# A graph-transformer layer on one core: transfers in two parts, a shorter sort, one more x buffer, and work moved between engines

### Which function is being tuned?

```python
xn = _layernorm(x)
h = relu(xn @ W1 + b1) @ W2 + b2                  # graph network
gnn = h + segment_sum(h[dst], src, 6250)          # 100,000 edges
hm = layernorm(xn) * g + b; k, q, v = split(hm @ kqv_w + kqv_b)
kp, qp = prm_exp(k, w), prm_exp(q, w)             # 256 features
y = (qp @ (v.T @ kp).T) / (qp @ kp.sum(0) + eps)
y = v + y @ proj_w + proj_b
y = y + gelu(layernorm(y) @ mlp_w1 + mlp_b1) @ mlp_w2 + mlp_b2
x = x + gnn + y
# feed-forward on a 2 x 2 Haar transform of the rows
ll = (a + b + c + d) * 0.5 of layernorm(x); ll_up = interp(ll, 512)
ll_new = gelu(ll_up @ fc1_w.T + fc1_b) @ fc2_w.T + fc2_b
x = x + haar_inverse(ll_new, lh, hl, hh)
```

### Which lines change?

- Every transfer of 125 partitions to or from a row tensor, of the edge lists and of the accumulator's rows is issued as two: partitions 0 to 111, and 112 to 124.
- The sort's last level stops before its last eight stages. The keys are transposed once more and read in that order; a maximum over each column block replaces the read of its last key. The stages of the last steps are dealt anew, and one transposition instead of ten comes late in its step.
- In the stages that follow a transposition, ScalarE copies half of the keys from PSUM to SBUF; VectorE did so before.
- The MLP pass has four x buffers instead of three, and two loads of that pass are issued in the second pass. The graph network's second weights and the last ones of the feed-forward block are loaded and split later in the pass.
- The product of the value matrix takes the sums `hk` as a high and a low half in the one-pass format (three products instead of two with 4-byte operands).
- In the last stage ScalarE scales the second tile's rows for the pooling (`xn4`), and GpSimd adds delta to the second tile, which VectorE did for both. GpSimd's order in a step is now: gathers, roots of the next pair, the add.

```diff
+            def move_rows(out, in_, done):
+
+                sp.dma_start(out[0:EVEN], in_[0:EVEN]).then_inc(done, 16)
+                sp.dma_start(out[EVEN:P], in_[EVEN:P]).then_inc(done, 16)
...
-SORT = [(level, bit) for level in range(1, 18) for bit in reversed(range(level))]
+SORT = [(level, bit) for level in range(1, 18) for bit in reversed(range(level)) if level < 17 or bit >= 8]
...
-             (2, 5), (4, 3), (2, 3), (2, 3), (3, 2), (2, 5), (9, 0), (3, 4), (1, 4), (3, 2), (3, 4))
+             (2, 5), (4, 3), (2, 3), (2, 3), (3, 2), (2, 5), (6, 0), (3, 3), (4, 3), (6, 0), (0, 0))
...
-TURNED_LATE = (6, 11, 12, 13, 15, 16, 17, 19, 20, 21)
+TURNED_LATE = (19,)
...
+            def lower_keys(part):
+
+                i = turned_part(part)
+                if i is not None:
+                    act.wait_ge(sort_tr, turns_before(i) + 2)
+                    act.copy(span_half(keys[i % 2], 0, low_span(i)), span_half(turn_bank[:, :], 0, low_span(i))).then_inc(keys_ok, 1)
...
-                    dve.wait_ge(sort_tr, (level - 10) * 2 + (bit == 6) + 2)
+                    dve.wait_ge(sort_tr, turns_before(i) + 2)
+                    dve.wait_ge(keys_ok, turns_before(i) + 2)
                     b_at = turn_bank[:, :]
-                    sort_op(dve.tensor_copy(half(a_at, 0, lo), half(b_at, 0, lo)))
-                    dve.wait_ge(sort_ok, sort_n[0] + 1)
...
-                    for h in (0, 1):
-                        pe.matmul(bk, w2_values[h][:, k, c * 128:(c + 1) * 128], hk[:, k, :],
-                                  start=k == 0 and h == 0, stop=False)
+                    high, low = (w2_values[h][:, k, c * 128:(c + 1) * 128].bitcast(F32R) for h in (0, 1))
+                    pe.matmul(bk, high, hk_high[k].bitcast(F32R), start=k == 0, stop=False)
+                    pe.matmul(bk, high, hk_low[k].bitcast(F32R), start=False, stop=False)
+                    pe.matmul(bk, low, hk_high[k].bitcast(F32R), start=False, stop=False)
...
             for i, bk in ((0, BC), (1, BD)):
-                dve.tensor_copy(hk[:, 2 * i:2 * i + 2, :].rearrange("p a b -> p (a b)"), bk[:, :])
+                seq(dve.tensor_copy(W2_HIGH[:, i * D:(i + 1) * D].bitcast(F32R), bk[:, :]))
+                for k in (2 * i, 2 * i + 1):
+                    dve.tensor_tensor(hk_low[k].bitcast(F32R), bk[:, (k % 2) * M:(k % 2 + 1) * M], hk_high[k], ALU.subtract)
...
-        z3 = [x3[:, 0], x3[:, 1], z_first[2]]
+        z3 = [x3[:, 0], x3[:, 1], z_first[2], z_first[0]]
...
+            def odd_rows(t):
+
+                pool.wait_ge(dl, t.u + 2)
+                pool.wait_ge(xu, t.u + 2)
+                o = z_of(t)[0:P, 1].rearrange("p (c m) -> p c m", m=2)
+                pool.tensor_tensor(o, o, dlt[0:P].unsqueeze(2).to_broadcast([P, HL, 2]), ALU.add).then_inc(o_ok, 1)
+
             steps = each_step(0)
             for a in range(STEPS):
                 gathers(units_before(BEFORE_MLP + sum(MLP[:a])) + RING)
-            gathers(units_before(BEFORE_LAST - JOIN) + RING)
+            gathers(units_before(BEFORE_LAST - spread(JOIN, 3)[2]) + RING)
             roots(steps[0])
-            for b in range(STEPS - 1):
+            roots(steps[1])
+            for b in range(STEPS):
                 gathers(units_before(BEFORE_LAST + sum(LAST[:b])) + RING)
-                roots(steps[b + 1])
-            gathers(UNITS)
+                if 0 < b and b + 1 < STEPS:
+                    roots(steps[b + 1])
+                odd_rows(steps[b])
...
+            def scaled_half(t):
+                act.wait_ge(rs_ok, t.u + 2)
+                act.wait_ge(llr, t.u + 1)
+                act.activation(xn4[0:P], x1_of(t, 1), ACT.Copy, scale=rs[0:P, t.s, 1:2]).then_inc(xn_ok, 1)
...
                 copy_llT(steps[b])
                 if 0 < b and b + 2 < STEPS:
                     copy_accT(steps[b + 2])
+                if b + 1 < STEPS:
+                    scaled_half(steps[b + 1])
                 tail_gelus(steps[b])
...
                 dve.wait_ge(xu, t.u + 2)
-                for m in (0, 1):
-                    o = z_of(t)[0:P, m].rearrange("p (c m) -> p c m", m=2)
-                    mm = dve.tensor_tensor(o, o, dlt[0:P].unsqueeze(2).to_broadcast([P, HL, 2]), ALU.add)
-                mm.then_inc(o_ok, 1)
+                o = z_of(t)[0:P, 0].rearrange("p (c m) -> p c m", m=2)
+                dve.tensor_tensor(o, o, dlt[0:P].unsqueeze(2).to_broadcast([P, HL, 2]), ALU.add).then_inc(o_ok, 1)
```

More of the change, by code:

```diff
@@ L8 @@
                               mybir.dt.int32)
-ALU, ACT = mybir.AluOpType, mybir.ActivationFunctionType
+ALU, ACT, AXIS = mybir.AluOpType, mybir.ActivationFunctionType, mybir.AxisListType
 N, D, E = 6250, 512, 100000
@@ L23 @@
 RING = 3 * BP
+EVEN, ROWS = 112, 2 * 16
 DST_BITS, SRC_BITS = 13, 13
@@ L33 @@
 assert PAIRS % BP == 0 and EDGE_ROWS * EDGE_COLS == E
-SORT = [(level, bit) for level in range(1, 18) for bit in reversed(range(level))]
+SORT = [(level, bit) for level in range(1, 18) for bit in reversed(range(level)) if level < 17 or bit >= 8]
 def sort_ops(i):
-    return sum((4 if bit == level - 1 and level < 17 else 2) + turned(k) for k, (level, bit) in enumerate(SORT[:i]))
+    return sum(4 if bit == level - 1 and level < 17 else 2 for level, bit in SORT[:i])
 def columns(i):
@@ L76, with turned_part, turns_before, low_span @@
 SORT_PARTS = sort_schedule()
+def turned_part(part):
+    if part < len(SORT_PARTS) and SORT_PARTS[part][0] < SORT_PARTS[part][1] and turned(SORT_PARTS[part][0]):
+        return SORT_PARTS[part][0]
+def turns_before(i):
+    return sum(turned(k) for k in range(i))
+def low_span(i):
+    level, bit = SORT[i]
+    across = level >= 10 and bit >= 7
+    return 2 ** bit if not across else 2 ** (bit - 10) if bit >= 10 else 128 * 2 ** (bit - 7)
+def span_half(v, c, lo):
+    return v.rearrange("p (h c l) -> p h c l", c=2, l=lo)[:, :, c]
 def spread(count, parts):
@@ L260, in build_program @@
         keys = [edge(COLS), edge(COLS)]
-        last_bits, last_tile = edge(4, dt=I32), edge(4)
+        last_bits, last_tile, last_keys = edge(4, dt=I32), edge(4), edge(4)
         within, in_last, iota_p = edge(4, NT, dt=F16), edge(4, NT, dt=F16), edge(P)
@@ L322, in build_program @@
         unused = [halves[0][:, 0:D], halves[0][:, D:2 * D], words(kp), words(rt)]
-        hk, kptv = x_in[:, 0].rearrange("p a (b c) -> p (a b) c", c=M), x_in[:, 1].rearrange("p a (b c) -> p (a b) c", c=M)
+        kptv = x_in[:, 1].rearrange("p a (b c) -> p (a b) c", c=M)
+        hk_high = [W2_HIGH[:, k * M:(k + 1) * M] for k in range(KC)]
+        hk_low = [G_HIGH[:, k * M:(k + 1) * M] for k in range(3)] + [W2_HIGH[:, KC * M:(KC + 1) * M]]
         mlp1_w = proj_w
@@ L389, in build_program @@
         x_ld, x2_ld, xt_ld = (pair(n) for n in ("x_in", "x2_in", "xT_in"))
-        x3_ld, y_ld, z_st = ([sem(f"{n}{k}") for k in range(3)] for n in ("x3_in", "y_in", "z_stored"))
+        y_ld = [sem(f"y_in{k}") for k in range(3)]
+        x3_ld, z_st = ([sem(f"{n}{k}") for k in range(4)] for n in ("x3_in", "z_stored"))
         acc_ld = pair("sums_in")
@@ L412, in build_program @@
         y_ok = pair("y_rows")
-        deg_tr, deg_ok, x1_ok, var_ok, rs_ok, llr, ll_tr, ll_t, f1, gl, f2, dl, xu, o_ok = (sem(n) for n in (
-            "degrees_transposed", "degree_rows", "x1_closed", "x1_variances", "x1_inverse_roots", "ll_rows", "ll_transposed", "llT", "fc1",
+        deg_tr, deg_ok, x1_ok, var_ok, rs_ok, xn_ok, llr, ll_tr, ll_t, f1, gl, f2, dl, xu, o_ok = (sem(n) for n in (
+            "degrees_transposed", "degree_rows", "x1_closed", "x1_variances", "x1_inverse_roots", "x1_halves_scaled", "ll_rows", "ll_transposed", "llT", "fc1",
             "gelu", "fc2", "delta", "x1_scaled", "out_rows"))
@@ L451, in _ @@
             sp.dma_start(wt, chunks(d["w_t"])).then_inc(kt_in, 16)
-            sp.dma_start(src_i[0:P], d["src"].rearrange("(p j) -> p j", p=P)).then_inc(e_in, 16)
-            sp.dma_start(dst_i[0:P], d["dst"].rearrange("(p j) -> p j", p=P)).then_inc(e_in, 16)
+            move_rows(src_i, d["src"].rearrange("(p j) -> p j", p=P), e_in)
+            move_rows(dst_i, d["dst"].rearrange("(p j) -> p j", p=P), e_in)
             for c in counters:
@@ L469, in store_r @@
                 sp.wait_ge(r_low, t.u + 2)
-                sp.dma_start(table_v[:, t.u * 2:t.u * 2 + 2, :], parted[t.b][0:P]).then_inc(r_st[t.b], 16)
+                move_rows(table_v[:, t.u * 2:t.u * 2 + 2, :], parted[t.b], r_st[t.b])
             for t in each_step(1):
@@ L482, in load_x2 @@
             def load_x2(t):
-                sp.dma_start(x2[t.b][0:P], x_d[:, t.u * 2:t.u * 2 + 2, :]).then_inc(x2_ld[t.b], 16)
+                move_rows(x2[t.b], x_d[:, t.u * 2:t.u * 2 + 2, :], x2_ld[t.b])
             sp.wait_ge(ev("rows_listed"), 1)
@@ L489, in store_y @@
                 sp.wait_ge(y_ok[t.s], t.j + 2)
-                sp.dma_start(rows(y_d)[:, t.u * 2:t.u * 2 + 2, :], y_out[0:P, t.s]).then_inc(y_st[t.s], 16)
```

(126 more changed lines are left out.)

13 lines of the change are left out of this document (7 added, 6 removed).

### What did one profiled run look like?

One profiled execution on the slowest core, in us unless ns is written; L12 is line 12 of the kernel. 1 busy time (PEld: TensorE's weight loads), 2 busy tenths in 40 slices (PEclk: granted clock), 3 DMA queues, 4 the chain that ended last, 5 costly groups with the idle time before them and its releaser, 6 DMA issues.

```text
span 1869.3 us, 27109 instructions
## 1 busy us (share of the span) xinstructions
PE 1583.8 (85%) x8983; PEld 1294.1 (69%) x8983; DVE 1150.5 (62%) x2550; ACT 829.5 (44%) x1896; POOL 1000.5 (54%) x1057
## 2 busy tenths in 40 slices
PE   5999999889678888888888876898888888588896
PEld 4778778777457777777777764776667767366664
DVE  5999998983244556655455544554554545287786
ACT  2244544444343334333434444655555554345552
POOL 3024434335555556666566666666666666355620
PEclk9999999999888899999899987999999999799998
DMA  6023322223235444555454555555555554556652
GB/s 183 26 69 117 95 86 91 82 83 115 79 99 158 140 136 143 163 158 171 147 155 152 154 163 176 162 173 176 173 170 176 172 177 148 151 174 201 207 167 75
DMA packets 88683, 263.65 MB, mean 141 GB/s; under 512 B 18555, under 2 KB 20603, under 8 KB 88546
## 3 DMA queue, kind: packets, MB, share of 16 engines
q1 hardware_dynamic: 47490, 149.05, 24.1%
q0 software_dynamic: 41056, 112.88, 21.2%
HBM read 210.64 MB, written 44.90 MB: 137 GB/s over the span
## 4 chain that ended last, share of the span: by engine, by line
PE 40%; DVE 23%; another core or an unknown queue 12%; issue 11%; ACT 6%; DMA 4%; POOL 2%; DVEq 1%; SPq 1%; POOLq 0%; ACTq 0%
DVE sb_weights L1573 6%; DVE sb_acc L1880 3%; PE bank L998 2%; PE bank L996 2%; PE bank L997 2%; ACT sb_weights L1381 2%; PE bank L1035 2%; PE bank L947 2%; PE turn_bank L947 2%; DVE sb_step L1754 1%; DMA sb_step<-sb_acc 1%; PE bank L1037 1%; PE bank L949 1%; PE bank L1036 1%
## 5 line engine op out<-in xcount | busy, mean ns | idle before, releaser
L683 POOL DMA_INDIRECT sb_weights<-hidden_rows,sb_weights x830 | 828.7, 998 | 487.7 <-issue 206.8
L1381 ACT ACTIVATE sb_weights<-sb_const,sb_weights 128x125 f16<-128x125 f16 x880 | 267.7, 392 | 89.3 <-PE turn_bank L949 52.1
L1880 DVE TENSOR_TENSOR sb_acc<-sb_acc,bank 125x257 f32 x220 | 92.8, 422 | 341.3 <-remote 216.4
L1880 DVE TENSOR_TENSOR sb_acc<-sb_acc,turn_bank 125x257 f32 x220 | 92.4, 420 | 180.7 <-remote 62.3
L1573 DVE TENSOR_TENSOR sb_weights<-sb_weights 128x512 f32<-128x512 f32 (+3 forms) x256 | 164.5, 684 | 3.6
L1299 ACT ACTIVATE sb_step<-sb_step 125x256 f32<-125x256 f32 x100 | 48.3, 506 | 217.5 <-DVE sb_step L1746 216.7
L788 PE MATMUL bank<-sb_w_parts,sb_x_high 128*125 128x512 f32 (+1 forms) x400 | 139.2, 348 | 0.6 <-issue 0.6
L650 POOL TENSOR_SCALAR sb_const<-sb_const 125x2 f32<-125x2 f32 x25 | 9.6, 384 | 238.4 <-ACT sb_step L1283 238.4
L790 PE MATMUL bank<-sb_w_parts,sb_x_low 128*125 128x512 f32 (+1 forms) x400 | 135.3, 338 | 0.4 <-issue 0.4
L789 PE MATMUL bank<-sb_w_parts,sb_x_high 128*125 128x512 f32 (+1 forms) x400 | 135.1, 338 | 0.1
L1420 ACT CAST sb_gelus_high<-bank 128x500 fp32r<-128x500 f32 x25 | 14.4, 578 | 260.7 <-remote 175.1
(11 more groups left out here) (374 smaller groups left out, 4417.4 us busy)
## 6 DMA issues: line engine op xcount, KB each, us to landing
sb_step<-x SPq DMA_DIRECT2D x55, 500.0 KB
sb_step<-x_t SPq DMA_DIRECT2D x50, 500.0 KB
sb_weights<-hidden_rows,sb_weights POOLq DMA_INDIRECT x830
y_rows<-sb_step SPq DMA_DIRECT2D x25, 500.0 KB
sb_weights<-x SPq DMA_DIRECT2D x20, 500.0 KB
sb_step<-y_rows SPq DMA_DIRECT2D x17, 500.0 KB
z_rows<-sb_step SPq DMA_DIRECT2D x17, 500.0 KB
sb_step<-z_rows SPq DMA_DIRECT2D x13, 504.0 KB
```

Of the source, the lines that this page charges most:

```text
L683: pool.indirect_dma_start(out=ring[:, r % RING * 2 + h, 0:HID], out_offset=None, in_=table, in_offset=bass.IndirectOffsetOnAxis(ap=row_of[ ...
L1381: mm = act.activation(hit[q % 2][:, i, :], iota_h[:, :], ACT.Abs, bias=less_lane[:, q * BP + i // 2, i % 2:i % 2 + 1])
L1880: dve.tensor_tensor(dst, dst, (BE, BH)[n % 2][0:P, 0:RW], ALU.add).then_inc(g_add, 1)
```

### How long did it take before?

| engine | busy, us | share of the span |
|---|---|---|
| TensorE (PE) | 1583.8 | 85% |
| VectorE (DVE) | 1150.5 | 62% |
| GpSimd (POOL) | 1000.5 | 54% |
| ScalarE (ACT) | 829.5 | 44% |

### What was expected?

VectorE and TensorE were taken to bound the first pass, TensorE the value matrix, GpSimd's ring the last stage. 34 us lost less 13, 8 and 4 gained made 9 us slower: 1889 us, between 1850 and 1912.

### Did it help?

New time over old: 1.0107, so slower.

The changed kernel takes 1898.4 us (median of 10 runs, 1888.9 to 1905.1); the kernel before took 1877.0 us in as many runs beside it. The ratio is 1.0107, with a 95% interval of 1.0074 to 1.0139: slower, by 1.1% and clear of the noise. The execution profiled took 1900.1 us, with a span of 1898.2 us.

What follows compares the result with a forecast made beforehand.

Steps and rivals of the forecast that it cites:

- A ring of add, gathers, roots and next delta, in 16 steps: Last stage: GpSimd's add, gathers and roots, then the next delta, take 11.6 us a step against about 9.4; loses 34 us.
- the stretch from the roots to the end of delta: Last stage, each step: ScalarE's scaling, VectorE's pooled rows and the next delta after the roots, about 3 us.
- Gain of the shorter sort and of the copies on ScalarE: First pass: 16 key copies and 16 exchange instructions leave VectorE, 10.9 us each; 13 of 21.8 us counted, TensorE almost full.
- Gain of the value matrix: Between the passes: 48 one-pass products take half of 16.6 us, less about 1 us for the extra split; 8 us saved.
- Gain of transfers in two parts: Store of 6.07 us before the last stage and the final store get shorter; 4 us saved.
- ScalarE's scaling: Last stage: counted only within the about 3 us from the roots to the next delta, with no separate gain.

### Why the forecast of slower held, and which terms were off

The main cause of the loss is the place of the delta add in GpSimd's in-order queue: add, then four to six gathers, then the inverse roots of the next pair, whose pooled rows VectorE's program works out before it makes the next delta. With the add alone moved there, the kernel before became 2.28% slower (1876.5 to 1919.1 us); with the add alone taken back, the changed kernel fell to 1853.1 us; and with the add left on GpSimd but the roots put ahead of the gathers it took 1851.1 us. The last of these shows that it is the order and not the work. It shows as well that the move itself gained nothing: 1851.1 and 1853.1 us are the same within the spread of the runs.

Point by point:

- **A ring of add, gathers, roots and next delta, in 16 steps.** Right in its members and its number of steps, too small in size: the prediction had 11.6 us a step against 9.4 before, a loss of 34 us; measured were 12.30 against 9.57, a loss of 43.7 us. In the mean of these steps it is 0.50 us from the start of delta to the add, 1.67 the add, 6.14 the gathers, 0.73 the roots and 3.26 to the start of the next delta. The term most under its size is the stretch from the roots to the end of delta, 3.7 us (3.26 and delta's own 0.42) for a forecast 3; the add took 1.67 for 1.41. With the add alone moved, and the scaling left on VectorE, that stretch was 0.46 us shorter and fifteen of the sixteen steps took 11.87 us, near the forecast 11.6.
- **Gain of the shorter sort and of the copies on ScalarE.** Forecast 13 of 21.8 us. Right: VectorE's first copy behind the pass started 13.3 us sooner (433.2 for 446.6 us), and VectorE was busy for 22.1 us less up to there. The relief was not all used; TensorE was busy for 397.4 of these 433.2 us. The extra split behind the pass then took about 1.5 us, which leaves the 11.8 us at the copy of the key sums.
- **Gain of the value matrix.** Forecast 8 us, as half of 16.6. From the copy of the key sums to that of the matrix it was 8.2 us less, but not by the step that was forecast: the matmuls took 16.1 us for 18.9, 2.8 us less, and the rest was a wait of VectorE behind the last of them, 1.1 us for 6.5. That wait is no property of the product: in two kernels with the same code up to there it was 5.0 and 6.5 us. So the product was not halved. TensorE ran it at a granted clock of 0.50, that is at 1.2 GHz, after 3.3 us in which it did nothing; the product with 4-byte operands had run at 0.69 and then at 1.00. What the new product takes at full clock no run shows. At the next product's copy 3.9 us of the gain were left (61.4 us from the key sums, for 65.3); with transfers in one part, and the same product, it was 66.2 us, so what the product alone is worth there is not settled.
- **Gain of transfers in two parts.** Forecast 4 us, from the store ahead of the last stage and the final one. Put back into one part they cost 14.9 us. The store ahead of the last stage went from 6.07 to 3.50 us, about as reckoned; the rest comes from transfers that the prediction left out, by the profiles mostly in the second pass and the MLP (1134.9 us with one part; 1116.3 to 1126.2 with two). This is the term with the largest relative error, and it is on the other side from the ring's.
- **ScalarE's scaling.** The prediction gave it no gain of its own. With the add back on VectorE a step of the last stage took 9.88 us against 9.57 before, although VectorE had 0.74 us less to do in each, and the stage was 6.2 us longer (226.5 for 220.3). The prediction put that at nothing; why it is longer stays open.

So the sum of forecast 34 - 13 - 8 - 4 = +9 us had the right sign, and the measured whole is +21 us (1877.0 to 1898.4). By the runs, the add cost 45.3 us (1853.1 to 1898.4) for a forecast 34, and the rest of the change gained 23.4 us (1876.5 to 1853.1) for a forecast 25. The first is the right mechanism, too small. The second is near by luck: the transfers gained far more than forecast, the product less, and the last stage without the add was longer.

The Trainium skill, in "DMA: Bandwidth & Descriptors", section "Why a DMA increments its semaphore by 16 and not by 1", says that a transfer runs on the largest number of engines, up to 16, that divides the sizes of its slowest dimension on both sides. By that rule 125 partitions go to 5 engines, 112 to 16 and 13 to 13. The store's 6.07 and 7.09 us in one part and 3.50 us in two agree with it; no run here counts the engines.

### What carries over to other kernels?

Before a small operation moves to another engine, read that engine's queue as a list: what stands behind it, and must any of that be done before the operation's own input is made? Read the queues of the other engines in the same way, as the link need not be one of data: here it was VectorE's program, which had the next pair's pooled rows ahead of this pair's delta. If the ring closes, the step's time is the sum of all that stands between, however low the engine's busy share is (here 54%). Put what others wait for ahead of bulk issues: a swap of two lines was worth 47 us (1898.4 to 1851.1). And for a transfer whose partition count has few divisors, as 125, try a part of a multiple of 16 and a rest: here that was worth 14.9 us (1913.3 to 1898.4).

### What did the runs show of the hardware?

GpSimd's add of 125 x 512 values took 1.67 us when VectorE's add of the other tile started 0.04 us ahead of it (1759.17 and 1759.21 us), and 1.17 us, by the groups' mean, in the same steps with the roots put first, where most of the adds started after VectorE's had ended. In both the instruction is the same. In that second kernel, adds that started 0.50 us behind the start of delta, just after VectorE's, took 1.66 us, and those that started 0.95 us behind it, in the middle of VectorE's, took 1.2 us: both kinds ended 2.17 us behind it. Those that started 2 us or more behind it took 1.16 to 1.18 us. So GpSimd's add makes next to no headway while VectorE's runs. The Trainium skill, in "SBUF — State Buffer", section "SBUF: two separate sides", says that GpSimd shares a port pair with VectorE's instructions of two SBUF inputs, that whichever starts first keeps it for the whole instruction, and that the other stands still. The start and end times agree with that; VectorE's own add kept its 0.69 us.

The Trainium skill says in "GPSIMD Engine Reference", section "Elementwise — side-by-side cycle accounting", that a two-input elementwise operation takes about 2.6 cycles an element; at 1.2 GHz an estimate for 512 elements is 1.1 us, and the 1.17 us agree.
